# Identity matmuls on TensorE ahead of six awaited PSUM fills, in a four-layer RWKV / perceiver / decoder kernel

## The chip, the cores and the metric

The kernel runs on one NeuronCore of a Trainium2 chip. The metric is the device time of one execution in microseconds (us), lower is better. Differences below about 0.5% (11 us) can hardly be told from none with the few runs made of a version.

## The reference

The input `x` is 16 sequences of 128 tokens with 256 channels, in float32; `ctx_2048` has the same shape. Four layers follow one another, each taking the output of the one before:

```
x = L0(x, ctx)            RWKV block, state taken from ctx
x = L1(ctx, x, mask)      perceiver: queries x, keys and values from ctx and x, then an MLP
x = L2(x, ctx, masks)     decoder: self-attention, cross-attention, MLP
x = L3(x, ctx)            RWKV block again

RWKV block:
  xa = layernorm(x);  sx = shift(xa) - xa
  five mixes  xk, xw, xv, xr, xg = xa + sx * (maa + tanh((xa + sx * maa_x) @ w1) @ w2)
  w = exp(-exp(td + tanh(xw @ td1) @ td2));  r, k, v = x? @ W?;  g = silu(xg @ Wg)
  per head (8 channels), token by token:  a = k v^T;  out = r (u * a + s);  s = a + w * s
  out = groupnorm(out) * gn_w + gn_b;  x1 = x + (out * g) @ Wo
  x1 + sigmoid(xr2 @ Fr) * (relu(xk2 @ Fk)^2 @ Fv)
perceiver: softmax attention with 16 heads over 256 keys, residual, rms norm, MLP of 1024
```

## The kernel before

**Tiling and staging.** A sequence (128 tokens, 256 channels as two halves of 128 partitions) is one unit of work. There are four streams, s0 to s3, each with buffers of its own; a round works on one sequence in each stream, and four rounds make one layer. So the program is four loops (RWKV0, perceiver, decoder, RWKV1) of four rounds. The first round of each loop is written out, the other three are a hardware loop on each engine.

**The order of the work.** Each layer is a Python generator per engine that yields at the end of a step (24 steps in RWKV, 16 in the perceiver, 29 in the decoder). `in_turns` interleaves the generators of the four streams: s0 begins, the others follow 2, 6 and 8 steps behind (`BEHIND`). The order of instructions on each engine is thereby fixed, the same on all engines. An engine waits in that order: what stands behind a waiting instruction of one stream waits with it, whichever stream it is of.

**PSUM banks.** Everything that TensorE writes goes to one of eight banks. Each named tile ("k", "vb.1.1", "y", ...) of a stream has a fixed bank; `BankRing` hands them out in the order of the program. `fill(h, q, name, inputs)` (L674) is called before each tile is filled. It issues the waits for the former tiles of that bank to have been taken out by ScalarE or VectorE, and for the tiles named in `inputs`. Waits on the same counter are merged into the one for the highest count. Some further inputs are awaited outside of it, behind the call: `y` waits for `r_state[0]` ahead of its first half and for `r_state[1]` ahead of its second, `var` for the squares, `scale` and `gscale` for `inverted` (the power -0.5 on GpSimd).

**The places that matter below.** In an RWKV stream:

- "k", "td1", "v", "td2", "r", "g": projections; `g` is followed by a tanh on ScalarE and by L1334 on VectorE.
- "vb.c.j" (c 0 to 1, j 0 to 3): v repeated over the rows, two matmuls with 32 rows each. VectorE multiplies it by k (L1344) and scans it twice (L1355).
- "y": the sum over the state, in two halves of four matmuls with 32 columns. The second half awaits L1361, the multiplication by r on VectorE behind the last scan of the stream.
- "gmean", "gvar", "gscale", "wo": group norm and output. Between "gvar" and "gscale" lies L1655, a power on GpSimd.
- "var", "scale", "fk", "fr", "fv": second norm and channel mix.

In the perceiver, "var0" awaits the squares that ScalarE makes of the attention's output, "scale0" the power of GpSimd (L1616); "hid.0", "hid.1" and "down" are the MLP.

All helpers record the matmuls at L694 (`mm`), transposes at L715, L879, L885, L963 and L1018. A float32 matmul of the program shows in the trace as two MATMUL records, one for each pass.

Of the kernel before, what the change touches and what calls it, by code (L numbers as in the profile page):

```python
# [26 lines left out]
P = 128  # L27
# [20 lines left out]
def _columns(fields):  # L48
# [23 lines left out]
    + [("m1", NC_ * HID), ("m2", HID // P * C)]  # L72
    + [(f"{w}b{a}", NC_) for a in (0, 1) for w in "qko"] + [(f"vb{a}", C) for a in (0, 1)]
    + [(f"ln{n}_{x}", NC_) for n in (1, 2, 3) for x in "wb"] + [("b1", HID // P), ("b2", NC_)])
ORDER = (("k", "w", "v", "r", "g"), ("w", "k", "v", "r", "g"))
STATE_W = 2 * NC_ * GB + NC_ * S8 * GB

# [259 lines left out]
def build_program(nc, x_in, ctx_in, state_in_, pmask_in, cross_in, ltor_in, const_in, rwkv0_in, perc_in, dec_in,  # L337
                  rwkv1_in, between, out):
    ring = BankRing()
    with ExitStack() as ctx:  # L340
# [181 lines left out]
        def const(name, i=0, w=P, rows=slice(0, P)):  # L522
            a = CONST[name][0] + i * w
            return cst[rows, a:a + w]
# [5 lines left out]
        def tile_of(h, q, name, banks=1):  # L530

            b = ring.bank[h.loop, q.s, name]
            return ps[:, b, :] if banks == 1 else ps[:, b:b + banks, :]
# [129 lines left out]
        def _(pe):  # L663
            def latest(h, name, s, counts):

                engine, count = ring.taking[h.loop, s, name]
                took = streams[s].act_took if engine == "A" else streams[s].dve_took

                new = (h.ahead if not isinstance(h.it, int) else h.it + h.ahead, count, h)
                key = took, h.loop  # L670
                if key not in counts or counts[key][:2] < new[:2]:
                    counts[key] = new

            def fill(h, q, name, banks=1, inputs=()):  # L674


                fixed = isinstance(h.it, int)
                counts = {}
                for tile in inputs:
                    latest(Place(h.loop, h.it).at(h.it, h.ahead), tile, q.s, counts)  # L680


                for it in ([h.it] if fixed else [2, 1]):
                    for loop, then, s, tile in ring.former[h.loop, it + h.ahead, q.s, name]:
                        now = Place(loop, then) if fixed or loop != h.loop else Place(loop, h.it).at(h.it, then - it)

                        if s != q.s or (loop, then) == (h.loop, it + h.ahead):
                            latest(now, tile, s, counts)
                for (took, _), (_, count, now) in counts.items():
                    pe.wait_ge(*took(now, count - 1))  # L690
                return tile_of(h, q, name, banks)

            def mm(o, lhsT, rhs, start=True, stop=True):
                return pe.matmul(o, lhsT, rhs, start=start, stop=stop, skip_group_check=True)  # L694
# [25 lines left out]
            def norm(h, q, i, n, mean=True, inputs=(), src=None):  # L720

                if mean:
                    o = fill(h, q, f"mean{i}", inputs=inputs)
                    for c in range(NC_):
                        m = mm(o[:, 0:N], const("mean"), (q.X if src is None else src)[:, c], start=(c == 0), stop=(c == 1))
                    m.then_inc(q.filled.sem, 1)
                    yield
                o = fill(h, q, f"var{i}")
                pe.wait_ge(*q.squared(h, n))
                by_token(o[:, 0:1], q.sq, const("mean")[:, 0:1]).then_inc(q.filled.sem, 1)  # L730
                yield
                o = fill(h, q, f"scale{i}")
                pe.wait_ge(*q.inverted(h, n))
                all_rows(o[:, 0:N], q.rs[:, 0:1], 1).then_inc(q.filled.sem, 1)
                yield

            def rwkv(h, q):
                w, R, order = weights[h.loop], RWKV, ORDER[h.loop // RWKV1]
                at_f = {x: order.index(x) for x in order}
# [992 lines left out]
def _rwkv_pack(a, l):  # L1732
# [5 lines left out]
    else:  # L1738
        maa = np.stack([a["maa_" + x] for x in ORDER[1]])
    w2 = a["maa_w2"].reshape(160, C)  # L1740
# [93 lines left out]
```

## Time and profile before

| | |
|---|---|
| median of 3 runs | 2213.97 us (2206.62 to 2219.17) |
| profiled execution | 2216.01 us |
| its span (first to last instruction) | 2214.1 us |
| TensorE busy | 1853.7 us, 84% |
| VectorE busy | 1187.1 us, 54% |
| ScalarE busy | 852.9 us, 39% |
| GpSimd busy | 615.9 us, 28% |
| mean granted TensorE clock | 0.865 of full speed |

Busy time is the time in which an engine executes. TensorE's clock has two levels in this trace, 2.4 GHz (1.0) and 1.2 GHz (0.5); a mean between them says how the time was divided. Busy time at the lower level is twice as long for the same work, so a high busy share doesn't mean much work. Waits are given with the instruction that released them.

### The profile page before, as it was taken

The numbers are of one execution on the slowest core, as the hardware profiler recorded it, in microseconds if no ns is written. First come the engines' busy times: TensorE is split into PE (matmuls) and PEld (weight loads), VectorE is DVE, ScalarE is ACT, GpSimd is POOL, SyncE is SP. The second block draws the span as 40 slices with busy tenths as digits, with TensorE's granted clock in tenths as the row PEclk, the third lists the DMA queues.
The fourth block names the chain that finished last, engine by engine and source line by source line (L and its number), as shares of the span: only waits on it lengthen the run. The fifth ranks groups of instructions, "written<-read, shape, count | busy, mean of one in ns | idle before, by whom it ended". The sixth has DMA issues, their size and how long they took to land.

```text
span 2214.1 us, 44823 instructions
## 1 busy us (share of the span) xinstructions
PE 1853.7 (84%) x16544; PEld 1604.2 (72%) x16544; DVE 1187.1 (54%) x2342; ACT 852.9 (39%) x2072; POOL 615.9 (28%) x484
## 2 busy tenths in 40 slices
PE   5889797988899898898788878778788779797987
PEld 4677685866778687787677768678677667685866
DVE  2847557384333333233676674765853736658374
ACT  2232131412344344444555645555554122141322
POOL 1544544352000000000122221211212434534443
PEclk9788796978899999999988989989889778796978
DMA  3000000000200000000200000000000000000000
GB/s 141 1 19 4 12 11 6 16 6 20 101 9 9 23 4 20 12 20 13 72 1 13 23 1 17 19 10 20 1 9 6 6 11 6 7 15 6 17 1 11
DMA packets 31057, 39.78 MB, mean 18 GB/s; under 512 B 7536, under 2 KB 30208, under 8 KB 30336
## 3 DMA queue, kind: packets, MB, share of 16 engines
q1 hardware_dynamic: 30848, 36.79, 5.1%
q8 instruction: 157, 2.57, 0.5%
q14 instruction: 52, 0.43, 0.1%
HBM read 28.38 MB, written 8.39 MB: 17 GB/s over the span
## 4 chain that ended last, share of the span: by engine, by line
PE 56%; issue 18%; DVE 15%; POOL 6%; ACT 2%; DMA 1%; DVEq 0%; SPq 0%; POOLq 0%; ACTq 0%
PE ps L694 53%; DVE arena L1355 4%; POOL rs L1655 3%; DVE arena L1344 2%; ACT arena L1056 2%; POOL arena L1679 2%; DVE arena L1452 1%; PE ps L1018 1%; DVE mx L1520 1%; POOL rs L1616 1%; DVE arena L1361 1%; DVE arena L1323 1%; DVE arena L1511 1%; DVE arena L1509 1%; ACT sq L1056 1%
## 5 line engine op out<-in xcount | busy, mean ns | idle before, releaser
L694 PE MATMUL ps<-arena,wa 128*128 128x128 f32 (+3 forms) x3968 | 559.7, 304 | 16.7 <-ACT arena L1056 5.3
L694 PEld LDWEIGHTS ps<-arena,wa 128*128 128x128 f32 (+3 forms) x3968 | 510.0, 208 | 56.1 <-issue 28.7
L694 PE MATMUL ps<-arena,wb 128*128 128x128 f32 (+4 forms) x3584 | 510.9, 305 | 15.3 <-DVE arena L1323 7.3
L694 PEld LDWEIGHTS ps<-arena,wb 128*128 128x128 f32 (+4 forms) x3584 | 464.6, 209 | 50.3 <-issue 27.9
L1056 ACT ACTIVATE arena<-ps 128x256 f32<-128x256 f32 (+4 forms) x448 | 260.3, 593 | 548.2 <-PE ps L694 456.8
L1616 POOL TENSOR_TENSOR rs<-sd,cst 128x1 f32<-128x1 f32 x128 | 108.0, 844 | 1032.8 <-ACT sd L1056 1032.8
L1355 DVE TENSOR_TENSOR_SCAN arena<-arena 128x128 f32<-128x128 f32 x512 | 245.6, 520 | 8.8
L1655 POOL TENSOR_TENSOR rs<-sd,cst 128x32 f32<-128x32 f32 x32 | 174.7, 5458 | 47.3 <-ACT sd L1056 47.3
L694 PE MATMUL ps<-arena 128*32 128x128 f32 (+2 forms) x3584 | 151.9, 308 | 25.2 <-issue 9.8
L1626 POOL TENSOR_TENSOR arena<-arena 128x256 f32<-128x256 f32 x160 | 116.0, 746 | 178.7 <-DVE arena L1323 177.9
L694 PEld LDWEIGHTS ps<-cst,sq 128*128 128x128 f32 x640 | 95.8, 216 | 84.8 <-issue 55.1
L694 PE MATMUL ps<-cst,sq 128*128 128x1 f32 (+1 forms) x640 | 101.6, 270 | 61.5 <-ACT sq L1056 48.1
L694 PEld LDWEIGHTS ps<-arena 128*32 128x32 f32 (+1 forms) x3584 | 113.4, 148 | 52.6 <-issue 28.0
L1056 ACT ACTIVATE sq<-xc 128x256 f32<-128x256 f32 x128 | 53.1, 415 | 217.8 <-DVE xc L1285 201.2
L694 PE MATMUL ps<-arena,cst 128*32 128x256 f32 (+1 forms) x640 | 77.3, 470 | 62.7 <-DVE arena L1361 56.9
L1056 ACT ACTIVATE arena<-ps,wb 128x128 f32<-128x128 f32 x288 | 86.0, 367 | 100.3 <-PE ps L694 100.2
L1452 DVE TENSOR_REDUCE arena<-ps 128x8 f32<-128x2048 f32 x32 | 73.4, 2292 | 79.2 <-PE ps L694 79.2
L1018 PE MATMUL ps<-cst,arena 128*128 128x128 f32 x512 | 85.4, 337 | 34.8 <-DVE arena L1511 21.3
L1344 DVE TENSOR_TENSOR arena<-arena,ps 128x254 f32<-128x254 f32 x256 | 102.4, 400 | 15.4 <-PE ps L694 15.1
L1018 PEld LDWEIGHTS ps<-cst,arena 128*128 128x128 f32 x512 | 77.2, 178 | 40.4 <-ACT arena L1056 15.9
L1056 ACT ACTIVATE sd<-ps,cst 128x1 f32<-128x1 f32 (+1 forms) x160 | 41.8, 263 | 161.2 <-PE ps L694 159.1
L1056 ACT ACTIVATE arena<-arena 128x254 f32<-128x254 f32 (+2 forms) x96 | 87.8, 915 | 33.4 <-DVE arena L1522 31.2
(107 smaller groups left out, 2348.4 us busy)
## 6 DMA issues: line engine op xcount, KB each, us to landing
between<-X SPq DMA_DIRECT2D x48, 128.0 KB, 1.7
xin<-between SPq DMA_DIRECT2D x48, 128.0 KB
wa<-in_dec SPq DMA_DIRECT2D x1, 4369.0 KB, 14.7
cin<-in_ctx SPq DMA_DIRECT2D x32, 128.0 KB
wb<-in_perc SPq DMA_DIRECT2D x1, 3723.0 KB, 18.3
wa<-in_rwkv SPq DMA_DIRECT2D x1, 2672.0 KB, 10.0
wb<-in_rwkv SPq DMA_DIRECT2D x1, 2672.0 KB, 10.2
xin<-in_x SPq DMA_DIRECT2D x16, 128.0 KB
```

What stands on the lines that cost most here:

```text
L694: return pe.matmul(o, lhsT, rhs, start=start, stop=stop, skip_group_check=True)
L1018: m = pe.transpose(o[:, n // 4, (n % 4) * T:(n % 4 + 1) * T], q.tt[:, n, :], const("ident"))
L1056: return nc.scalar.activation(o, i, fn, **kw)
L1323: m = V.scalar_tensor_tensor(by_row(q.tmp[n % 2][:, c]), by_row(pair(h, q, f"maa.{n}")[:, c]), vec(w, R, "maa", 2 * n + c), sxc(c), ALU.ad ...
L1344: V.tensor_tensor(q.kv[c][:, j::4].rearrange("p j (b t) -> p j b t", b=GB)[:, :, :, 1:T], by_row(q.kk[h.loop][:, c])[:, :, 0:T - 1].rearra ...
L1355: m = V.tensor_tensor_scan(q.kv[c][:, s], q.ws[:, c].rearrange("p b t -> p (b t)"), q.kv[c][:, s], 0.0, ALU.mult, ALU.add)
L1361: V.tensor_tensor(q.kv[1], q.kv[1], wide(q.rr[:, 1], S8), ALU.mult).then_inc(q.r_state[1].sem, 1)
L1452: V.tensor_reduce(q.mxp[:, 2 * u:2 * u + 2, HD + 1::SLOT].rearrange("p t j -> p j t"), tile_of(h, q, f"ps{b}.{u}", 4).rearrange("p j (t k) ...
L1616: G.tensor_tensor(q.rs[:, 0:1], q.sd[:, 0:1], const("mhalf", w=1), ALU.pow).then_inc(q.inverted.sem, 1)
L1626: G.tensor_tensor(rows(q.xf[n]), rows(q.tmp[n % 2]), q.xap[:, :, 1:T + 1], ALU.add).then_inc(q.xf_ready.sem, 1)
L1655: G.tensor_tensor(q.rs[:, :], q.sd[:, :], const("mhalf", w=RH), ALU.pow).then_inc(q.inverted.sem, 1)
L1679: G.tensor_tensor(q.tt[:, 0:NH // 2], q.tt[:, 0:NH // 2], wide(m, NH // 2), ALU.add).then_inc(q.s_add.sem, 1)
```

## The change

At six places `fill` now issues a number of matmuls of the identity by the identity (128x128 by 128x128, float32) into the first 128 columns of the bank, once the bank is free and before the real fill. The real fill starts with `start=True` and overwrites them. The counts per stream and round are 8 at "vb.1.1", 4 at "vb.1.3", 4 at "y" and 2 at "gscale" in both RWKV loops, and 4 at "var0" and 3 at "scale0" in the perceiver; the decoder has none. That is 18 x 16 x 2 = 576 matmuls in the RWKV loops and 7 x 16 = 112 in the perceiver. In order to put them between, `fill` issues the waits for the bank first, then the identity matmuls, then those waits for `inputs` that the first ones don't cover. This order holds for every fill, also where no matmul is added.

```
+AWAKE = ({'vb.1.1': 8, 'vb.1.3': 4, 'y': 4, 'gscale': 2}, {"var0": 4, "scale0": 3}, {}, {'vb.1.1': 8, 'vb.1.3': 4, 'y': 4, 'gscale': 2})
...
                 fixed = isinstance(h.it, int)
                 counts = {}
-                for tile in inputs:
-                    latest(Place(h.loop, h.it).at(h.it, h.ahead), tile, q.s, counts)
-
-
                 for it in ([h.it] if fixed else [2, 1]):
...
                 for (took, _), (_, count, now) in counts.items():
                     pe.wait_ge(*took(now, count - 1))
+                for _ in range(AWAKE[h.loop].get(name, 0)):
+                    mm(tile_of(h, q, name, banks)[:, 0:P] if banks == 1 else tile_of(h, q, name, banks)[:, 0, 0:P],
+                       const("ident"), const("ident"))
+                free, counts = counts, {}
+                for tile in inputs:
+                    latest(Place(h.loop, h.it).at(h.it, h.ahead), tile, q.s, counts)
+                for key, (new, count, now) in counts.items():
+                    if key not in free or free[key][:2] < (new, count):
+                        pe.wait_ge(*key[0](now, count - 1))
                 return tile_of(h, q, name, banks)
```

## Rows read from the trace of the kernel before

**Rows 1.** The page: busy time of each engine; granted clock in 40 slices.

```profile
PE 1853.7 (84%) x16544; PEld 1604.2 (72%) x16544; DVE 1187.1 (54%) x2342; ACT 852.9 (39%) x2072; POOL 615.9 (28%) x484
...
PEclk9788796978899999999988989989889778796978
```

**Rows 2.** Windows, one for each loop: stretch, busy per engine, granted clock, DMA.

```profile
36.00:545.00 509.00, 433.42 (x3143) 362.17 (x3142) 307.96 (x764) 135.82 (x447) 231.84 (x187) 0.80 0.04 10
545.00:1020.00 475.00, 421.38 (x4620) 364.14 (x4619) 148.56 (x243) 205.45 (x424) 8.11 (x15) 0.94 0.07 23
1655.00:2214.00 559.00, 467.77 (x3416) 396.42 (x3414) 314.53 (x786) 149.31 (x485) 235.68 (x194) 0.81 0.03 9
```

**Rows 3.** Windows within RWKV0's last round, and the end of the one before.

```profile
452.30:472.80 20.50, 17.30 (x78) 12.80 (x79) 19.31 (x44) 3.01 (x9) 9.67 (x9) 0.50 0.00 1
486.40:506.90 20.50, 15.52 (x90) 11.66 (x91) 16.42 (x37) 1.06 (x4) 12.49 (x6) 0.50 0.06 14
394.30:401.10 6.80, 6.35 (x30) 6.36 (x31) 0.43 (x1) 0.29 (x1) 4.89 (x1) 0.50 0.01 4
403.70:448.90 45.20, 44.87 (x388) 39.92 (x387) 20.97 (x60) 21.38 (x75) 15.46 (x23) 1.00 0.04 13
```

**Rows 4.** Timeline of PE: start, us, line, op, tiles, count, idle before and releaser.

```profile
452.48 4.78 PE L694 MATMUL ps<-arena,wa 32*128 32x128 f32 x20 [0.74 <-DVE arena L1323]
...
468.32 1.08 PE L694 MATMUL ps<-arena,cst 128*32 128x256 f32 x8 [2.44 <-DVE arena L1361]
...
479.37 0.64 PE L694 MATMUL ps<-arena,cst 128*32 128x256 f32 x8 [0.50 <-DVE arena L1361]
...
487.55 0.66 PE L694 MATMUL ps<-cst,rs 128*32 128x128 f32 x8 [3.83 <-POOL rs L1655]
```

**Rows 5.** Timeline of DVE and of POOL in the same stretch.

```profile
475.14 0.42 DVE L1334 SCALAR_TENSOR_TENSOR arena<-arena,ps 128x256 f32<-128x256 f32 x1 [3.16 <-ACT arena L1056]
...
481.86 5.55 POOL L1655 TENSOR_TENSOR rs<-sd,cst 128x32 f32<-128x32 f32 x1 [0.34 <-ACT sd L1056]
...
495.29 0.42 DVE L1385 SCALAR_TENSOR_TENSOR X<-ps,xin 128x256 f32<-128x256 f32 x1 [0.28 <-PE ps L694]
```

**Rows 6.** Timeline of PE in the second part of that round.

```profile
490.53 1.06 PE L694 MATMUL ps<-cst,sq 128*128 128x32 f32 x4
491.40 3.76 PE L694 MATMUL ps<-arena,wa 128*128 128x128 f32 x16
...
497.57 0.66 PE L694 MATMUL ps<-cst,rs 128*32 128x128 f32 x8 [1.25 <-POOL rs L1655]
...
504.67 3.10 PE L694 MATMUL ps<-arena,wa 128*128 128x128 f32 x16
...
512.18 0.64 PE L694 MATMUL ps<-arena,cst 128*32 128x256 f32 x8 [1.86 <-DVE arena L1361]
...
514.13 5.25 PE L694 MATMUL ps<-arena,wa 128*128 128x128 f32 x32
...
521.88 5.60 PE L694 MATMUL ps<-arena,wa 128*128 128x128 f32 x48
```

**Rows 7.** Timeline of PE: mean0 of s0 in round three; the back edge behind it.

```profile
273.99 0.61 PE L694 MATMUL ps<-xin,cst 128*128 128x128 f32 x4
...
394.75 1.06 PE L694 MATMUL ps<-cst,sq 128*128 128x32 f32 x4 [2.77 <-issue]
```

**Rows 8.** A window and the timeline of PE in the perceiver.

```profile
745.80:749.30 3.50, 3.29 (x22) 2.50 (x23) 1.29 (x2) 0.00 (x0) 0.45 (x1) 0.51 0.00 0
...
690.02 1.15 PE L694 MATMUL ps<-arena 32*128 32x256 f32 x16 [1.22 <-DVE arena L1452]
...
744.74 0.61 PE L694 MATMUL ps<-cst,sq 128*128 128x1 f32 x4 [0.78 <-ACT sq L1056]
...
755.92 0.84 PE L694 MATMUL ps<-cst,sq 128*128 128x1 f32 x4 [2.39 <-ACT sq L1056]
...
825.08 0.32 PE L715 MATMUL ps<-cst,rs 128*128 128x128 f32 x1 [1.01 <-DVE arena L1452]
```

## The prediction

> **What bounds the kernel now.** I read four views. First the page: TensorE is busy 84% of the span, VectorE 54%, and the granted clock of TensorE is 0.865 in the mean [rows 1]. In the row of clocks the reader is to see that the lower digits stand together at both ends of the span. Second, windows by loop: the clock is 0.80 and 0.81 in the two RWKV loops and 0.94 in the perceiver [rows 2]. With the two levels 1.0 and 0.5, a mean of 0.80 says that 40% of the 509 us were spent at 1.2 GHz, 204 us; 0.81 of 559 us gives another 212 us. Third, windows inside one round: there are two stretches of 20.5 us at 0.50, in which TensorE is busy 17.30 and 15.52 us, a shorter one of 6.8 us, and one of 45.2 us at full clock in which it is busy 44.87 us [rows 3]. The RWKV rounds repeat this pattern about every 130 us (mean0 of s0 starts at 273.99, and a round later at the left edge of the dense stretch, 403.7: 129.7 us) [rows 3, 7], so one round can be walked through and multiplied by eight. Fourth, the timeline of that round: who is late at each hand-over.
>
> In the dense 45 us TensorE alone sets the end. In the first slow stretch VectorE does: it is busy 19.31 of 20.50 us, and TensorE stands 2.44 us for L1361 at its end [rows 3, 4]. In the second one the end is passed on between the power on GpSimd (5.55 us), TensorE at half clock and VectorE (16.42 us busy) [rows 3, 5]. So a faster TensorE gives back only those parts of the slow stretches where others wait for it.
>
> **Price of one identity matmul.** It is two records with 128 columns. At full clock 48 such records took 5.60 us, 0.117 each; at half clock 16 took 3.76 us, 0.235 each [rows 6]. So one costs 0.23 or 0.47 us. In the RWKV loops 576 x 0.23 = 132 us are added, in the perceiver 112 x 0.23 = 26 us; at half clock it would be twice that. Against this: if every slow stretch of the RWKV loops went, the work in it (a share of 0.8 of 416 us, from 17.30 and 15.52 of 20.50) would take half, 166 us less. The two sums are nearly equal, hence TensorE's busy time tells little; it matters what lies in waits. The ends for the RWKV loops are thus 166 us gained (all added work in waits) and about 130 us lost (all in the way, nothing gained), and the walk decides between them.
>
> **Does the clock answer?** The clock fell where TensorE was busy, but with matmuls of 32 rows or 32 columns: the stretch from 452.3 holds 20 records of 32 rows, the "vb" pairs and "y" with 32 columns, with 17.30 of 20.50 us busy and no rise [rows 3, 4]. It came back at 472.8 behind "k", "td1" and "r", which use the whole array. An identity matmul uses all 128 rows and columns, as these do, so I take it that 8 in a row raise it too.
>
> A rule speaks against this: the Trainium skill ("TensorE: Matmul & The Clock Gate", PE-mode transpose) says that transposes through TensorE do not count as busy in the way that matmuls do. The added ones are plain matmuls in the code, but both operands are an identity; no run here shows such a one. If it held for them, the fourth rival below would be the result.
>
> **Walk through a round, first slow stretch.** Ahead of the second half of y of s0 stand 8 + 4 + 8 + 4 = 24 added ones, 5.5 us. The work from 452.48 to 464.8 is 12.3 us at half clock and 6.2 us at full: together 11.7, so TensorE is still at y before L1361 is. The added ones cost nothing, and the start at 468.32 stays, as VectorE sets it. If the clock did not rise they would be 11.3 us in front of it, of which the wait covers 2.44. Behind it, y, k, td1 and r run at half clock up to 472.8: 4.5 to 5 us that become 2.5. L1334, which waits 3.16 us for the tanh of g, starts 2.2 us earlier [rows 5]. Then come 4 at vb.1.3 and 4 at y of s1, 1.8 us, of which the wait of 0.50 us there covers part [rows 4]: gvar of s0 is 0.9 us earlier, and with it the power and gscale. The 2 at gscale lie in its wait of 3.83 us.
>
> **Second slow stretch.** That wait is still there, so I expect the clock to fall behind it as now. Then 8 added ones at vb.1.1 of s2 run at half clock, 3.7 us, in front of gvar of s1 and wo of s0. They bring the clock back: gvar and wo shrink from 1.06 + 3.76 [rows 6] to 0.6 + 2.0 (16 records at 0.117 and the last one's tail). wo ends at -0.9 + 3.7 - 2.2 = +0.6 us; L1385 of VectorE waited only 0.28 us for it, so VectorE is about 0.3 us late [rows 5, 6]. gscale of s1 comes 2 us later, which nobody feels before 503.5. y of s2 and wo of s1 (1.08 + 3.10) shrink by 1.5 us. The 4 at vb.1.3 of s3 give back part, the 4 at y of s3 lie in the wait of 1.86 us; there the round is 1.0 us ahead. fk of s0, half of it slow now (the first 5.25 us of 32 records would be 3.9), saves 1.4 us, but gscale of s2 behind it waits for its power, so nothing is added to the 1.0 us.
>
> **Back edge.** Behind a stall of 2.77 us that the trace lays to nobody (the end of the hardware loop) the clock is at half for 6.8 us, with 6.35 us of work [rows 3, 7]. No added matmul stands right there, but where the step falls depends on the shift and on the 2 of gscale of s2. If it goes, 3.4 us are gained. I count half, 1.7 us. The 2 at gscale of s3 stand in dense work: +0.5.
>
> Sum of a round: -1.0 - 1.7 + 0.5 = -2.2 us; for eight rounds -18 us. The bounds of this term: -6 us a round (all of 2.2, 3.4 and fk's 1.4 kept, less the 0.5) and +4 (the rival below).
>
> **Perceiver.** Behind var0 of s0 and of s1 the clock falls for 3.4 us each (a window of 3.50 us at 0.51, busy 3.29) [rows 8]; kept up, this gives 2 x 1.7 = 3.4 us a round. Added are 28 matmuls a round, 6.4 us: the 4 at var0 lie in waits of 0.78 us (s0, s2) and 2.39 us (s1) but not for s3; the 3 at scale0 lie in a wait only for s3. That leaves 3.2 us, of which a wait of 1.22 us behind scale0 of s2 absorbs 1.2 [rows 8]. Net -1.4 us a round, -6 us; bounds -14 (all cost hidden) and +13 (no gain, 3.2 a round).
>
> **The waits split in two.** Fills with inputs may now have one wait more on the same counter. In the dense 45.20 us, which hold many fills with waits, TensorE is busy 44.87 us [rows 3], so its queue is ahead and I take 0; if a twentieth of a microsecond showed at each of the some 600 such fills of the program it would be 29 us, and that is the upper bound. As a gain I see none. No engine but TensorE gets an instruction, no DMA and no queue is touched; the loop body grows, and its back edge with its 2.77 us could grow too, from 0 to about 1 us for each of the three hardware-loop rounds of a loop.
>
> **Sum.** 2216.0 - 18 - 6 = 2192 us for an execution such as the profiled one (span 2214.1 and 1.9 around it). The median shown is 2.0 us below that execution, hence 2190 us, -1.1%. From no change (within 0.5%, 11 us, which is what the measurement can tell) it is 13 us away.
>
> **Rivals.**
> - *Kept up further.* The clock stays up at gscale and over the back edge in most rounds, and the waits of VectorE for g shrink in full: 5 us a round and 2 in the perceiver, 48 us: 2166 us. For it: the round is short of work at only a few points. Against: the 3.83 us wait for the power is untouched. Chance 0.22.
> - *Paid back.* The clock rises, but what is gained behind L1361 is lost in the 8 at vb.1.1 of s2 and at the dense places: -0.5 us a round, nothing in the perceiver, 2210 us. For it: VectorE is busy 19.31 of 20.50. Chance 0.20.
> - *The eight in the way (slower).* At vb.1.1 of s2, behind the wait for the power, the 8 run at half clock and the clock doesn't come back before wo of s0. Then wo ends 3.7 us later, the 4 at vb.1.3 add 1.9, and the wait of 1.25 us at gscale of s1 covers only part: +3.5 to +4.5, less 1.0 from the first stretch, about +3 us a round, 24 us: 2238 us. It decides from the point where wo of s0 ends more than 2 us later against its round than now. Chance 0.14.
> - *It doesn't do what it says.* Identity by identity does not lift the clock,. Then 24 x 0.47 = 11.3 us less 2.44 in the first stretch and 24 x 0.47 less some 5 us of waits in the second, some 15 us a round of which VectorE's own work hides a third: +80 us, 2295 us. Chance 0.04.
> - Forecast as walked, 2178 to 2203 us: chance 0.40.
>
> **Numbers.** Faster by over 0.5% (below 2203): 0.40 x 0.92 + 0.22 + a little of "paid back" = 0.61. Slower (above 2225): 0.14 + 0.04 and a rest of 0.02 from the split waits = 0.20. Same: 0.19. The range from 2148 to 2232 leaves out the last rival and part of the third above and the far end of the first below. The bounds of the split waits (29 us) and of the perceiver (-14 to +13) lie within it when added to the likeliest.
>
> **What would show it.** Right: mean clock from 0.865 to above 0.93; no 20 us stretch at 0.50 in an RWKV round; the idle time before L1334 shorter by some 2 us where it was 3.16; TensorE busy about as long as before, 1830 to 1870 us. Wrong: RWKV windows still at 0.80 (the clock doesn't answer); round length unchanged at 129.7 us although the clock is up (paid back); wo of s0 late against gscale of s0 by more than 2 us (the eight in the way); gaps of TensorE in the dense stretch (split waits).

## The result, and the profile after

| | before | changed |
|---|---|---|
| median of 10 runs each | 2215.03 us (2206.62 to 2225.33) | 2231.68 us (2222.02 to 2239.13) |
| ratio, 95% interval | | 1.0067 (1.005 to 1.0085) |
| profiled execution / its span | 2216.01 / 2214.1 us | 2232.78 / 2231.0 us |
| mean granted clock | 0.865 | 0.925 |

The changed kernel is 0.7% slower. The forecast was 2190 us: the sign was wrong, and the time is 42 us above it.

The page of the changed kernel, to be held against [rows 1]:

```profile
PE 1949.4 (87%) x17920; PEld 1710.7 (77%) x17920; DVE 1189.1 (53%) x2342; ACT 853.9 (38%) x2072; POOL 616.4 (28%) x484
...
PEclk9998898989999999999889989889889789899989
...
L700 PE MATMUL ps<-cst 128*128 128x128 f32 x1376 | 221.2, 314 | 15.3 <-DVE arena L1458 6.6
```

The low digits at both ends of the clock row have gone, the other engines do the same work as before, and TensorE is busy 95.7 us longer. (All line numbers of the helpers are 6 higher: L694 is now L700, L1361 is L1367, L1334 is L1340, L1655 is L1661.)

The windows by loop [rows 2]:

```profile
36.00:545.00 509.00, 469.50 (x3664) 404.72 (x3664) 306.69 (x757) 133.19 (x437) 231.40 (x186) 0.92 0.03 10
545.00:1020.00 475.00, 432.72 (x4829) 377.77 (x4829) 149.91 (x247) 206.40 (x432) 8.70 (x16) 0.97 0.07 24
1655.00:2214.00 559.00, 500.36 (x3886) 431.83 (x3884) 312.00 (x778) 144.59 (x471) 234.76 (x192) 0.91 0.03 8
```

So the clock did answer: 0.80 to 0.92 and 0.81 to 0.91. Where the time went is seen when the trace is cut by loop, from the first matmul of s0 in a loop to that of the next one (the start of its "mean0", in the perceiver "pq0"; the last loop up to "fv" of s3), in us:

| | RWKV0 + RWKV1 | perceiver + decoder |
|---|---|---|
| before | 1068.1 | 1121.4 |
| changed | 1095.6 (+27.5) | 1110.6 (-10.8) |

The two differences make +16.7 us, as the spans do (+16.9). The RWKV loops, forecast at -18, hold the whole loss, at a higher clock. It is not spread evenly over their eight rounds, as the walk took it. The lengths of the rounds, from mean0 of s0 to the next, in us (the last of a loop to the mark that ends the column above):

| | RWKV0: 1 | 2 | 3 | 4 | RWKV1: 1 | 2 | 3 | 4 |
|---|---|---|---|---|---|---|---|---|
| before | 122.95 | 130.65 | 129.67 | 124.89 | 160.14 | 129.65 | 129.74 | 140.45 |
| changed | 121.61 | 134.76 | 133.21 | 128.19 | 173.68 | 130.47 | 129.57 | 144.11 |

RWKV1's first round alone holds 13.5 of the 27.5 us, and its second and third lose next to nothing.

The first slow stretch of the same round as in [rows 4], on TensorE's timeline of the changed kernel. The round begins at 410.19, 6.5 us later than the 403.7 of before:

```profile
410.19 0.61 PE L700 MATMUL ps<-xin,cst 128*128 128x128 f32 x4
...
458.61 2.05 PE L700 MATMUL ps<-cst 128*128 128x128 f32 x16
...
464.39 0.38 PE L700 MATMUL ps<-vhi,up_r 32*128 32x256 f32 x1 [0.97 <-DVE arena L1350]
...
465.47 2.08 PE L700 MATMUL ps<-cst 128*128 128x128 f32 x8 [0.59 <-DVE arena L1350]
...
472.51 3.39 PE L700 MATMUL ps<-cst 128*128 128x128 f32 x16
...
476.26 1.16 PE L700 MATMUL ps<-cst 128*128 128x128 f32 x8
477.35 1.07 PE L700 MATMUL ps<-arena,cst 128*32 128x256 f32 x16
478.35 3.72 PE L700 MATMUL ps<-arena,wa 128*128 128x128 f32 x28
```

and the window over its middle, with VectorE's last instruction ahead of "y", and its waits for g:

```profile
465.30:475.60 10.30, 10.13 (x43) 9.01 (x44) 10.09 (x22) 1.70 (x5) 3.77 (x3) 0.51 0.01 2
```

```profile
474.02 1.23 DVE L1367 TENSOR_TENSOR arena<-arena 128x1024 f32<-128x1024 f32 x1
...
482.60 0.42 DVE L1340 SCALAR_TENSOR_TENSOR arena<-arena,ps 128x256 f32<-128x256 f32 x1 [3.61 <-ACT arena L1062]
```

The reader is to see three things. The eight ahead of vb.1.1 of s0 run at full clock (16 records in 2.05 us), but then come waits for VectorE (0.97 and 0.59 us), and behind them the clock is at half for 10.3 us although TensorE is busy 10.13 of them. In there stand 4 + 8 added matmuls, 2.08 and 3.39 us. And the two halves of "y" of s0 now follow one another without a gap (16 records in 1.07 us from 477.35): VectorE had ended L1367 at 475.25. The wait of 2.44 us of [rows 4] has not been filled but overrun. L1340 waits 3.61 us where L1334 waited 3.16 [rows 5].

The second slow stretch [rows 4 and 6]:

```profile
495.83 0.65 PE L700 MATMUL ps<-cst,rs 128*32 128x128 f32 x8 [2.51 <-POOL rs L1661]
...
498.89 3.78 PE L700 MATMUL ps<-cst 128*128 128x128 f32 x16
...
503.04 0.63 PE L700 MATMUL ps<-cst,sq 128*128 128x32 f32 x4
503.51 2.03 PE L700 MATMUL ps<-arena,wa 128*128 128x128 f32 x16
```

The eight ahead of vb.1.1 of s2 stand behind the wait for the power, at half clock: 3.78 us in front of gvar of s1 and wo of s0. wo itself shrinks from 3.76 to 2.03 us, less than they cost.

Two further stretches of the changed kernel stand against this. In the second round of RWKV1, the same loop body as in its last, the clock is up ahead of "y" of s0:

```profile
1882.11 2.05 PE L700 MATMUL ps<-cst 128*128 128x128 f32 x16
...
1887.87 0.64 PE L700 MATMUL ps<-arena,cst 128*32 128x256 f32 x8 [1.62 <-DVE arena L1367]
```

Here the second half of "y" still waits for VectorE, and y of s0 ends within 0.03 us of where it ended before. The opposite is the first round of RWKV1, behind "y" of s0, first before, then changed:

```profile
1735.00:1755.00 20.00, 17.15 (x112) 13.57 (x111) 8.01 (x21) 6.26 (x19) 10.92 (x9) 0.81 0.00 1
```

```profile
1734.00:1754.00 20.00, 19.28 (x83) 15.04 (x83) 7.25 (x20) 3.70 (x11) 6.28 (x6) 0.50 0.01 1
```

These are the same 20 us of the round. The clock is at half for all of them, where before it was 0.81, and TensorE is busy 19.28 us of them, with fills among the work. The second half of "y" of s0 starts 1.3 us late in this round, gscale of s0 7.8 us.

### The profile page after: what moved, and what is told of

It is laid out like the page before. It is cut to its first block, busy times and chain, and to the rows that moved or that the text cites. A ratio compares the mean times of both kernels' runs of the same rounds, so it can differ in the third digit from the quotient of the medians.

```text
span 2231.0 us, 47544 instructions
## 1 busy us (share of the span) xinstructions
PE 1949.4 (87%) x17920; PEld 1710.7 (77%) x17920; DVE 1189.1 (53%) x2342; ACT 853.9 (38%) x2072; POOL 616.4 (28%) x484
## 4 chain that ended last, share of the span: by engine, by line
PE 54%; issue 23%; DVE 12%; POOL 7%; ACT 2%; DMA 1%; DVEq 0%; SPq 0%; POOLq 0%; ACTq 0%
PE ps L700 51%; POOL rs L1661 3%; DVE arena L1361 2%; POOL arena L1685 2%; ACT arena L1062 2%; DVE arena L1458 1%; DVE arena L1350 1%; POOL rs L1622 1%; PE ps L1024 1%; DVE mx L1526 1%; DVE arena L1517 1%; DVE arena L1329 1%; POOL arena L1651 1%; DVE arena L1515 1%; PE ps L885 1%
## 5 line engine op out<-in xcount | busy, mean ns | idle before, releaser
L700 PE MATMUL ps<-arena,wa 128*128 128x128 f32 (+3 forms) x3968 | 522.7, 291 | 13.2 <-ACT arena L1062 6.0
L700 PEld LDWEIGHTS ps<-arena,wa 128*128 128x128 f32 (+3 forms) x3968 | 476.4, 197 | 45.5 <-issue 23.1
L700 PE MATMUL ps<-arena,wb 128*128 128x128 f32 (+4 forms) x3584 | 469.9, 288 | 12.4 <-DVE arena L1329 3.6
L700 PEld LDWEIGHTS ps<-arena,wb 128*128 128x128 f32 (+4 forms) x3584 | 425.9, 194 | 40.6 <-issue 21.0
L1361 DVE TENSOR_TENSOR_SCAN arena<-arena 128x128 f32<-128x128 f32 x512 | 245.1, 519 | 8.8
L700 PE MATMUL ps<-cst 128*128 128x128 f32 x1376 | 221.2, 314 | 15.3 <-DVE arena L1458 6.6
L700 PEld LDWEIGHTS ps<-cst 128*128 128x128 f32 x1376 | 194.2, 219 | 33.3 <-DVE arena L1458 8.0
L1661 POOL TENSOR_TENSOR rs<-sd,cst 128x32 f32<-128x32 f32 x32 | 174.5, 5452 | 84.0 <-ACT sd L1062 84.0
L700 PE MATMUL ps<-arena 128*32 128x128 f32 (+2 forms) x3584 | 143.9, 299 | 20.8 <-issue 6.5
L700 PEld LDWEIGHTS ps<-arena 128*32 128x32 f32 (+1 forms) x3584 | 108.4, 143 | 47.1 <-issue 25.3
L700 PEld LDWEIGHTS ps<-cst,sq 128*128 128x128 f32 x640 | 89.6, 203 | 63.1 <-issue 39.0
L700 PE MATMUL ps<-cst,sq 128*128 128x1 f32 (+1 forms) x640 | 95.6, 260 | 41.7 <-ACT sq L1062 29.3
L1350 DVE TENSOR_TENSOR arena<-arena,ps 128x254 f32<-128x254 f32 x256 | 102.9, 402 | 23.6 <-PE ps L700 21.7
## 6 DMA issues: line engine op xcount, KB each, us to landing
wb<-in_perc SPq DMA_DIRECT2D x1, 3723.0 KB, 18.5
```

The source lines that it names most:

```text
L1350: V.tensor_tensor(q.kv[c][:, j::4].rearrange("p j (b t) -> p j b t", b=GB)[:, :, :, 1:T], by_row(q.kk[h.loop][:, c])[:, :, 0:T - 1].rearra ...
L1361: m = V.tensor_tensor_scan(q.kv[c][:, s], q.ws[:, c].rearrange("p b t -> p (b t)"), q.kv[c][:, s], 0.0, ALU.mult, ALU.add)
L1661: G.tensor_tensor(q.rs[:, :], q.sd[:, :], const("mhalf", w=RH), ALU.pow).then_inc(q.inverted.sem, 1)
```

## The experiments

All ratios are to the kernel before, run beside the experiment on the same chip; its medians there were 2215.86 (e1 to e4), 2214.18 (e5 to e8) and 2211.91 us (the others). "RWKV" and "rest" are the two columns of the table above, from each profiled execution. Each is one trace, and e1 and e2, which have the same RWKV code, differ by up to 2.6 us in one round, so differences of a few us in these columns are weak.

| kernel | median us | ratio (95%) | clock | RWKV | rest |
|---|---|---|---|---|---|
| e1_split_only | 2201.96 | 0.992 (0.9898 to 0.9941) | 0.866 | 1068.9 | 1110.7 |
| e2_perc_only | 2203.56 | 0.9938 (0.9921 to 0.9954) | 0.874 | 1067.4 | 1113.9 |
| e3_no_eights | 2208.57 | 0.9973 (0.9956 to 0.9991) | 0.899 | 1070.6 | 1110.3 |
| e4_thin | 2222.53 | 1.0036 (1.0017 to 1.0056) | 0.924 | 1085.5 | 1113.8 |
| e5_bridge | 2188.18 | 0.9896 (0.9872 to 0.992) | 0.905 | 1055.3 | 1107.6 |
| e6_eights_s01 | 2239.14 | 1.0121 (1.0097 to 1.0145) | 0.912 | 1089.1 | 1124.9 |
| e7_eights_s23 | 2233.62 | 1.0099 (1.0076 to 1.0122) | 0.910 | 1077.8 | 1128.3 |
| e8_order_only | 2215.88 | 1.0015 (0.9999 to 1.003) | 0.864 | 1067.5 | 1121.5 |
| e9_bridge | 2187.46 | 0.9882 (0.9845 to 0.9919) | 0.899 | 1053.2 | 1112.2 |
| e10_gscale | 2202.94 | 0.9956 (0.9936 to 0.9977) | 0.889 | 1063.1 | 1111.5 |
| e11_moved | 2255.97 | 1.0195 (1.0159 to 1.0232) | 0.898 | 1119.4 | 1120.5 |
| e12_bridge_rounds | 2181.31 | 0.9856 (0.9826 to 0.9887) | 0.898 | 1042.7 | 1112.2 |

### The split waits alone, and the perceiver alone (e1, e2)

```
# e1                       # e2
-AWAKE = ({...}, ...)      -AWAKE = ({...}, ...)
+AWAKE = ({}, {}, {}, {})  +AWAKE = ({}, {"var0": 4, "scale0": 3}, {}, {})
```

> All counts zero: the waits of fill stand in the new order, no identity matmul is issued. Theory A (the loss is the added matmuls at half clock in TensorE's own chain): equal to the kernel before within 4 us, clock 0.865. Rival B (the waits split in two cost): 5 to 17 us slower than before, with the clock unchanged.

> Only the perceiver's 4 and 3. Theory A: the perceiver and the round behind it are some 6 to 11 us shorter, as in the trace of the changed kernel, so about 8 us faster than before (2207). Rival B: 5 to 17 us less whatever is split, so near 2215 or above. Rival C (a gain in the perceiver is only a shift of phase that later rounds give back): within 3 us of before.

e1 has no added matmul and is 0.8% faster than before, which neither of its two expectations had. All of it lies outside the RWKV loops (1110.7 against 1121.4). So the fair base for the added matmuls is e1, which holds the same waits: against it they cost some 1.5% (1.0067 / 0.992, through the kernel before), 30 us by the medians. The -10.8 us of the changed kernel there is thus not from identity matmuls. e2, which has the perceiver's, is no faster than e1 there (1113.9); its time meets the expectation, but not for the reason given.

### Without the eights (e3), and with thin ones (e4)

```
# e3
-AWAKE = ({'vb.1.1': 8, 'vb.1.3': 4, 'y': 4, 'gscale': 2}, ...
+AWAKE = ({'vb.1.3': 4, 'y': 4, 'gscale': 2}, ...
# e4: counts as in the change, weights of 32 columns
-    mm(tile_of(h, q, name, banks)[:, 0:P] ..., const("ident"), const("ident"))
+    mm(tile_of(h, q, name, banks)[0:32, 0:P] ..., const("ident", w=32), const("ident"))
```

> As the changed kernel without the 8 at vb.1.1. Theory A: the eights run at half clock ahead of y of s0 and of gvar of s1 and cost more than they bring: 15 to 30 us faster than the changed kernel, 2200 to 2215, while the clock in the RWKV loops falls from 0.92 to about 0.87. Rival D (the eights are what keeps the clock up, the loss is made by the 4 and 2 in dense places): slower than the changed kernel, 2235 to 2250.

> The same counts at the same six places, but each with 32 of the identity's columns as weights (128x32 by 128x128, into 32 partitions). Same time on TensorE, a quarter of the array. If the clock answers to the whole array being used, it stays near 0.865 and the kernel is far slower, 2270 to 2320 us, since all of the added time is then paid at half clock; it prices the added time without its return. If it answers to TensorE being busy at all: 0.92 and 2232 as the changed kernel.

Taking the eights away takes 25.0 us out of the RWKV loops (1095.6 to 1070.6) and 23 us off the median; the other loops are alike (1110.6 and 1110.3). Of the 25.0 us, 15.9 are in RWKV1's first round (173.68 against 157.80). The 4 + 4 + 2 that stay leave these loops 2.5 us above before. Window of RWKV0 in e3 and in e4:

```profile
36.00:545.00 509.00, 467.15 (x3460) 397.71 (x3458) 307.82 (x762) 136.26 (x447) 231.47 (x187) 0.85 0.04 10
```

```profile
36.00:545.00 509.00, 470.58 (x3690) 397.74 (x3691) 305.97 (x756) 134.28 (x441) 231.03 (x186) 0.91 0.03 10
```

With weights of 32 columns the clock is 0.91 against 0.92 with full ones here, and 0.924 against 0.925 over the span. The reason that the prediction gave (an identity matmul uses all of the array, as "k" and "r" do) is not borne out. e4 is slower than before too, though 10 us less in the RWKV loops than the change; 6.8 of these are in RWKV1's first round (166.87 against 173.68). Why thin ones cost less there was not followed up.

### Which eights (e6, e7)

```
+for _ in range(AWAKE[h.loop].get((name, q.s), 0)):   # counts by stream; 4, 4, 2 and the perceiver's as in the change
# e6: ('vb.1.1', 0): 8, ('vb.1.1', 1): 8        e7: ('vb.1.1', 2): 8, ('vb.1.1', 3): 8
```

> The changed kernel with the 8 at vb.1.1 only in streams s0 and s1 (first slow stretch, ahead of y of s0). My walk had these 24 added ones lie for nothing in TensorE's wait for L1361, so by it this kernel equals the one without eights (2208). The trace of the changed kernel shows the 8 of s1 run at half clock, 3.86 us, and y of s0 late: by that it is 8 to 16 us slower than 2208, 2216 to 2224.

> The 8 at vb.1.1 only in s2 and s3 (second slow stretch, ahead of gvar of s1 and wo of s0). If these are the dear ones (the third rival of the prediction), 15 to 20 of the 23 us between the changed kernel and the one without eights are here: 2223 to 2228. If both pairs cost alike: 2216 to 2222.

Against e3 (1070.6), the eights of s0 and s1 add 18.5 us to the RWKV loops and those of s2 and s3 add 7.2; together 25.7, which is the 25.0 of all four. So the larger share is in front of "y" of s0, where the prediction had counted nothing. By rounds it is uneven: 10.8 of the 18.5 and 3.5 of the 7.2 us are in RWKV1's first round (168.60 and 161.34 against 157.80 in e3). e6 also shows what it hangs on. In its last RWKV0 round the eights of s1 run at full clock, and "y" of s0 waits for VectorE as before. It is the only one of RWKV0's last three rounds in which they do. The first line below is from the round ahead of it, the others from the last:

```profile
338.66 3.64 PE L700 MATMUL ps<-cst 128*128 128x128 f32 x16
...
469.67 2.05 PE L700 MATMUL ps<-cst 128*128 128x128 f32 x16
...
475.43 0.64 PE L700 MATMUL ps<-arena,cst 128*32 128x256 f32 x8 [1.62 <-DVE arena L1367]
```

The last round takes 123.65 us, against 124.88 before and 128.20 in the changed kernel. In the two ahead of it the eights of s1 ran at half clock (16 records in 3.78 and 3.64 us), "y" followed without a wait, and they take 132.15 and 132.55 us where before took 130.65 and 129.67. Against e3, the two rounds ahead are 0.3 and 3.2 us longer and the last is 1.6 us shorter. The medians of e6 and e7 lie above all that was expected, for a second reason: their loops other than RWKV take 1124.9 and 1128.3 us, where e3's take 1110.3.

### The wait order without split waits (e8)

```
+for tile in inputs:                      # behind the bank's own tiles, into the same counts
+    latest(Place(h.loop, h.it).at(h.it, h.ahead), tile, q.s, counts)
 for (took, _), (_, count, now) in counts.items():
     pe.wait_ge(*took(now, count - 1))    # merged, no matmul, no second wait
```

> No identity matmul; waits on one counter are merged as in the kernel before, but those for the bank are issued ahead of those for the inputs. If the 14 us of the new order come from the awaited input being last (nothing is left to issue when it arrives): near 2202. If they come from there being separate waits, or from a shift of the code against the clock's changes at the back edge of the perceiver's loop: near 2215.

The order alone brings nothing (1.0015, interval from 0.9999 to 1.003). What e1 has and e8 has not shows at the end of the perceiver's hardware loop. TensorE's timeline there, first before, then e1, e8 and e7:

```profile
769.96 0.48 PE L694 MATMUL ps<-arena 32*128 32x128 f32 x2 [1.76 <-issue]
772.73 3.62 PE L694 MATMUL ps<-arena 32*128 32x128 f32 x62 [2.29 <-issue]
```

```profile
770.24 1.97 PE L700 MATMUL ps<-arena 32*128 32x128 f32 x56 [2.28 <-issue]
```

```profile
768.95 0.48 PE L693 MATMUL ps<-arena 32*128 32x128 f32 x2 [1.86 <-issue]
771.72 3.49 PE L693 MATMUL ps<-arena 32*128 32x128 f32 x62 [2.29 <-issue]
```

```profile
772.77 0.70 PE L700 MATMUL ps<-arena 32*128 32x128 f32 x11 [2.29 <-issue]
776.05 3.52 PE L700 MATMUL ps<-arena 32*128 32x128 f32 x53 [2.57 <-issue]
```

Before, e8 and e7 stall twice for nothing that the profile shows, and the some 60 records behind run at half clock; e1 stalls once, and 56 records take 1.97 us. e1 and e8 compute the same with the same matmuls and differ only in the waits that TensorE's loop body holds. The perceiver's third and fourth rounds, which begin behind these back edges, take 125.75 and 125.10 us before, 125.87 and 125.42 in e8, 121.01 and 119.84 in e1: 10.0 of the 10.7 us that e1 gains outside the RWKV loops. That the place of the stalls follows from where the body's code lies is my inference; no run isolates it. The traces speak for it in one point: with each of these stalls goes a transfer of 16 KB on the DMA queue for instructions, begun between 1.1 us before the stall and 0.4 us into it, one for the one stall of e1 and two for the two of before, e8 and e7.

### Filling only waits, to their size (e5, e9, e10, e12)

```
# e10: gscale alone, by stream
+AWAKE = ({('gscale', 0): 14, ('gscale', 1): 5}, {}, {}, {('gscale', 0): 14, ('gscale', 1): 5})
# e5, e9: and between the halves of "y", ahead of the wait for the second
 for c in range(NC_):
+    for _ in range((5, 1, 5, 5)[q.s] if c == 1 else 0):
+        mm(tile_of(h, q, "y")[:, 2 * P:3 * P], const("ident"), const("ident"))  # e9: start=False, stop=False
     pe.wait_ge(*q.r_state[c](h))
# e12: e9, both kinds left out in RWKV1's first round
+    ... if h.loop == RWKV0 or not isinstance(h.it, int)
```

> Added ones only where the trace of before shows TensorE standing: 14 at gscale of s0 (3.83 us), 5 at gscale of s1 (1.25), and 5, 1, 5, 5 (s0 to s3) between the two halves of y, ahead of the wait for r_state[1]; none at vb, none in the perceiver. Theory A (added work is free in a wait and the clock it keeps is worth something): below the kernel with the new order alone, 2180 to 2198, mean clock above 0.90. Rival (the clock is worth nothing in these stretches since VectorE and GpSimd set the end): 2200 to 2206, with the clock up all the same.

> The bridge again (14 at gscale of s0, 5 of s1; 5, 1, 5, 5 between the halves of y), the added ones inside y now accumulate into the unused columns of the bank, so that y keeps its first half. Same time as the first bridge, 2184 to 2195, about 1% faster than before and 2% faster than the changed kernel; RWKV rounds near 128.3 and 126.8 us against 130.7 and 129.7.

> The bridge at gscale alone, nothing in y. It stands against the two parts of the bridge: if keeping the clock up behind the power on GpSimd is what pays, 2188 to 2196; if the matmuls between the halves of y pay, 2198 to 2204, like the new order of waits alone (2202).

> The bridge without RWKV1's first round, where the trace of the first bridge shows no wait for the added ones to lie in (gscale of s0 waited 0.56 us there and ended 3.3 us later; the round took 167.2 us against 160.1). Theory A: 5 to 8 us faster than the bridge, 2178 to 2188. Rival (the clock falls elsewhere and takes it back): equal to the bridge within 3 us.

In e5 the first half of "y" is missing from the sum: the start flag of the added matmuls, though they write other columns of the bank, ended the sum that stood open there. That agrees with the Trainium skill ("PSUM — Partial Sum Buffer", The four PSUM rules), by which such a flag acts on the whole bank. e9 adds without the flag and takes the same time.

The fills at gscale alone take 5.0 us out of the RWKV loops in the trace (e10), with those in "y" it is 14.9 us (e9). By the medians e10 (0.9956) is no faster than e1 (0.992), which has no fill at all, and it falls where the expectation put it if only the fills in "y" pay. So what e10 gains at gscale is not shown; that those in "y" are needed is (0.9882 against 0.9956). In e9 RWKV1's first round is the exception: 167.24 us against 160.14 before; without fills in it the same round takes 157.61 us (e12). e12 is the fastest: 1.4% below the kernel before (by its trace 9.2 us of that lie outside the RWKV loops, as in e1, and are not from the fills), and about 2.1% below the changed one (0.9856 / 1.0067 = 0.979, through the kernel before; the two were not run side by side). Two more lines in its source make L1655 and L1361 of before L1663 and L1369. Its last RWKV0 round, with the fill in the middle of "y" of s0 and the one at gscale of s0:

```profile
450.86 1.08 PE L700 MATMUL ps<-arena,cst 128*32 128x256 f32 x8
451.88 2.50 PE L700 MATMUL ps<-cst 128*128 128x128 f32 x10
454.40 0.64 PE L700 MATMUL ps<-arena,cst 128*32 128x256 f32 x8
454.96 3.72 PE L700 MATMUL ps<-arena,wa 128*128 128x128 f32 x28
...
467.64 3.29 PE L700 MATMUL ps<-cst 128*128 128x128 f32 x28
471.52 0.43 PE L700 MATMUL ps<-cst,rs 128*32 128x128 f32 x8 [0.60 <-POOL rs L1663]
...
474.08 2.03 PE L700 MATMUL ps<-arena,wa 128*128 128x128 f32 x16
```

From the first half of "y" to the second it is 3.54 us, before it was 3.52 (464.80 to 468.32): the fill costs nothing. The 28 records behind it take 3.72 us, and wo takes 2.03 instead of 3.76 [rows 6].

### The eights moved into the wait (e11)

```
# as the change, without 'vb.1.1': 8, and between the halves of "y" of every stream
+    for _ in range(8 if c == 1 else 0):
+        mm(tile_of(h, q, "y")[:, 2 * P:3 * P], const("ident"), const("ident"), start=False, stop=False)
```

> The changed kernel with its 8 a stream moved from vb.1.1 to between the halves of y, where TensorE waits for L1361: the same number of added matmuls, 688. If place and not number costs (theory A), the RWKV loops go from 1095.6 us in the changed kernel's trace to 1070 to 1080, and the kernel to 2205 to 2216. If the number costs (rival: TensorE is simply full), it stays within 8 us of the changed kernel, 2224 or more.

This missed the 2205 to 2216 us by 40 and lies 24 us above the changed kernel too, which neither expectation had, though the place is that of e12. With place and number both other than in e12 (8 for every stream, against 5, 1, 5, 5, and the 4, 4 and 2 kept), it doesn't settle what each of the two costs. Round two of RWKV0 takes 138.36 us, against 130.65 before. In the round behind it:

```profile
348.93 2.08 PE L700 MATMUL ps<-cst 128*128 128x128 f32 x8
350.93 1.08 PE L700 MATMUL ps<-arena,cst 128*32 128x256 f32 x8
351.94 3.49 PE L700 MATMUL ps<-cst 128*128 128x128 f32 x16
355.36 0.64 PE L700 MATMUL ps<-arena,cst 128*32 128x256 f32 x8
```

Ahead of the first half stand 4 at half clock (2.08 us), and the 8 take 3.49 us of a wait of 2.44. s1, where before waited 0.50 us [rows 4], gets as many.

## Why the prediction was wrong

The starts and ends inside RWKV0's last round, in us from its first matmul (the round ahead of it is alike within 0.1 us in the first three rows, but for e3's, 66.3, 85.1 and 92.4):

| end of | before | changed | e3 | e12 |
|---|---|---|---|---|
| y of s0 | 65.7 | 68.2 | 65.9 | 65.3 |
| gscale of s0 | 84.5 | 86.3 | 83.9 | 82.2 |
| wo of s0 | 91.5 | 95.4 | 91.0 | 86.4 |
| round | 124.9 | 128.2 | 125.3 | 122.4 |

- **Does the clock answer?** Right in the outcome (0.80 to 0.92, no stretch of 20 us at half left), wrong in the reason (e4). The rule of the Trainium skill ("TensorE: Matmul & The Clock Gate", PE-mode transpose), weighed there, does not extend to plain matmuls of an identity: these lifted the clock. For transposes no run here shows it.
- **Price of one.** Nearly right: a block of eight takes 2.05 us at full clock, of which 0.07 overlap with what follows, 0.25 us each and not 0.23; at half clock it takes 3.78 us, 0.47 each.
- **The failed step: "The added ones cost nothing, and the start at 468.32 stays".** It set all work from 452.48 on at full clock. The added matmuls brought TensorE ahead of VectorE, which sets the pace by L1350; TensorE had to wait there, and behind these waits the clock was at half again, so that 12 of the 24 ran at half (the last 8 not to their end) and TensorE became the late engine at "y". That the waits made the clock fall is my reading of the order; no run isolates it. y of s0 ends 2.5 us later (table), where I had the start unmoved and the end 0.4 us earlier. The eights' part of it is priced by e6 against e3: 18.5 us in the two loops, 10.8 of them in RWKV1's first round. The step holds where the clock stays up: in the second and third rounds of RWKV1 y of s0 ends unmoved (within 0.03 us), gscale ends 0.6 and 0.9 us earlier, as the walk had it, and the rounds change by +0.8 and -0.2 us.
- **A second failed step: "one round can be walked through and multiplied by eight".** RWKV1's first round takes 160.14 us before, with a wait of 5.50 us in "y" of s0 and of 0.56 us at its gscale, so it is not the round that was walked. It holds 13.5 of the 27.5 us lost. And even within one loop body the same code did or didn't lose, as its clock stood.
- **k, td1, r and g behind y.** The first 28 records take 3.72 us instead of 5.27, as forecast in kind. But gscale, 2.5 us late at y, is still 1.8 us late: two fills of four stand between. L1340 does not start earlier, its wait is 3.61 us and not 3.16 less 2.2. The 1.0 us a round did not come here.
- **The 8 ahead of gvar of s1 and wo of s0.** I had the mechanism and the 3.7 us (3.78), with wo ending 0.6 us later in sum. It ends 3.9 us later: 1.8 are there at gscale already, where a gain was to stand, and 2.1 are added behind it. By e7 against e3 the eights of s2 and s3 cost 7.2 us.
- **Back edge, 1.7 us a round.** No gain to be seen there: the stalls at the two back edges of RWKV0 stay (2.61 and 2.94 us against 3.02 and 2.77), and so does half clock behind them (0.63 in the 7.2 us behind the second).
- **Perceiver, -6.** Its fills brought nothing (e2 against e1). The 10.8 us which came there are those of e1, of which the prediction named no cause. The one bound that I set for the loop body, 0 to 1 us for each back edge, had the wrong sign and was too narrow: e1 gains 4.7 and 5.3 us in the two rounds behind the perceiver's back edges.
- **The split waits, 0.** Right within the RWKV loops: e1 stands 0.8 us above before.
- **TensorE busy 1830 to 1870 us.** Wrong: 1949.4. The added 1376 records are 161 us at 0.117 each, and TensorE's busy time rose by 95.7, so the higher clock gave back some 65 us, not as much.

Of the rivals, "the eight in the way" came nearest with 2238 us, and its point of decision (wo of s0 over 2 us late) was passed. But it saw them only at s2; by the runs 72% of the cost of the eights (18.5 of 25.7) arises at s0 and s1. The 11.3 us less the 2.44 stood in the text as the case of a clock that does not rise at all; the case that came, a clock that rises and falls again in front of the wait, had no price.

Where the gain can be had is shown by the waits of TensorE for its inputs in RWKV0 (total, times, longest), first before, then the change, then e12:

```profile
PE ps L694 <- DVE arena L1361: 29.4, 16, 4.0
PE ps L694 <- POOL rs L1655: 21.9, 10, 3.8
```

```profile
PE ps L700 <- POOL rs L1661: 18.9, 12, 2.5
...
PE ps L700 <- DVE arena L1367: 1.6, 1, 1.6
```

```profile
PE ps L700 <- POOL rs L1663: 13.8, 10, 2.4
PE ps L700 <- DVE arena L1369: 5.7, 8, 1.2
```

The change spent 288 identity matmuls on this loop, 67 us at 0.234, and removed 31 us of these two waits; e12 spent 140, 33 us, and removed 32. In these rounds, what a wait could hold was free, and what was more stood in the way.

**What stays open.** Why the rounds of the perceiver and the decoder, which most of the experiments leave as they are, differ by 4 to 7 us from kernel to kernel. The stalls go with a part of it. Of all the traces, the four with two stalls at each back edge of the perceiver (before, e6, e7, e8) take 125.1 to 127.1 us for each of its last two rounds, the others 119.3 to 123.6, but for one of 125.3 in e4. e6 and e7 stall twice at the decoder's too; its third round takes 153.3 us before and 156.6 in e6. But e11 stalls once at each and still takes 1120.5 us. What decides between one stall and two, what makes the clock fall in one round and not in the next of the same code, and how much of the RWKV loops' own differences comes from either, no run shows.

## What to carry to other kernels

Matmuls that keep TensorE's clock up belong directly behind the last real work and in front of the wait that they fill, as many as that wait holds at the clock that the trace shows there, stream by stream (in e12 5 in a wait of 2.44 us at half clock, 14 in one of 3.83 us at full clock); not several steps ahead of it, where another engine's pace turns them into late work. Where a wait stands before them, their price should be taken at half clock too, as the worse case: here the same fills cost nothing in rounds at full clock and over 2 us in rounds at half. A round that differs in length from the one walked through (here 160 us against 130) needs a walk of its own. A gain in loops that the edit does not touch should be sought in a run with the edit emptied, as e1, before it is put down to the edit.

## What the runs showed of the hardware that was not expected

- In the changed kernel TensorE was busy 10.13 of 10.30 us at a granted clock of 0.51 (the pairs of 32 rows, the matmuls of 32x128 and 12 of the identity). And weights of 32 columns in the added matmuls gave the mean clock of full ones, 0.924 against 0.925 (e4).
- At the back edge of the perceiver's hardware loop TensorE stands once or twice for 1.7 to 2.6 us with no releaser, with the same work around it (before and e8 twice, e1 once).
- With a start flag set in other columns of a bank the sum open in it came out wrong, without the flag it came out right (e5 and e9, alike but for the flags).
- The clock is not bound to the code: the same loop body ran ahead of "y" of s0 at full clock in RWKV1's second round and at half in RWKV0's last.
- RWKV1's first round, written out once, reacts on its own: 160.14 us before, 173.68 in the changed kernel, 167.24 in e9, 157.61 in e12.
